# Hybrid attention and state-space block on one core: a PSUM copy moved ahead in the last wide pair of tiles, and the step-size chain split by sequence, with the second sequence's series on GpSimd

### Which function is being tuned?

```python
# attention: 16 heads of 8 channels, with relative positions, causal
atten = jax.nn.softmax(qk - mask, axis=-1)
out = jnp.einsum('bhnm,bhmd->bhnd', atten, vx).transpose(0, 2, 1, 3).reshape(b, n, d)
...
# mixer: 32 heads, chunks of 64 tokens
zxbcdt = u @ W_in
xBC = zxbcdt[..., DI:DI + CONV_DIM]
dt = jax.nn.softplus(zxbcdt[..., -NH:] + dt_bias)
A = -jnp.exp(A_log)
xBC = jax.nn.silu(_causal_dwconv(xBC, conv_w, conv_b))
...
y = _ssd(x * dt[..., None], A * dt, Bh, Ch)     # uses cumsum(A * dt) in each chunk
```

### What was edited?

In attention, for the pair of tiles 14 and 15 of each head, VectorE copies the transposes of tile 10 before it starts on the maxima of tile 14, not between those of 14 and 15. In the mixer the step sizes are computed by sequence: TensorE makes the raw steps of sequence 0 ahead of the first convolution matmul; VectorE runs the whole chain of sequence 0 on tiles half as wide, and of sequence 1 the bias, |raw|, 2 + e and its reciprocal; GpSimd does the remaining 17 steps of sequence 1. ScalarE's exponential is one for each sequence. The cumulative sums of sequence 1 wait for GpSimd.

```diff
 
             def step(it, m):
                 early = m % 2 and m % TILES >= WIDE
+                copy_first = m % TILES // 2 == TILES // 2 - 1
+                if m % 2 == 0 and copy_first:
+                    turned_copy(it, m - TURN)
                 if due(it, m) and not early:
                     row_max(it, m)
                 if m % 2:
                     if due(it, m - PV) and ends_head(m - PV):
                         out_copy(it, (m - PV) // TILES)
-                    if due(it, m - TURN - 1):
+                    if due(it, m - TURN - 1) and not copy_first:
                         turned_copy(it, m - TURN - 1)
                     if due(it, m) and early:
                         row_max(it, m)
...
     cum_g = cum_parts.rearrange("(g b) r n -> g b r n", g=G)
     LNS, FFNS, TURNED = 2, 2, 3
     SERIES = [1 / k for k in range(11, 1, -2)]
-    DT_STEPS = GB + 9 + len(SERIES)
-    DT_ABS = GB + 1
+    DT_STEPS = 10 + len(SERIES)
+    DT_ABS = 2
+    DTV_STEPS = 4
+    POOL_STEPS = 7 + 2 * len(SERIES)
     HALF = SH // 2
     CG = CONV // P
...
         cv_ok, tap_ok, cvd_ok, sl_ok = sem("c_conv_in"), sem("c_last_tap"), sem("c_conv_step"), sem("c_conv_done")
         z_ok, zc_ok = sem("c_z"), sem("c_z_done")
         dt_ok, dts_ok, dte_ok = sem("c_dt_raw"), sem("c_dt_step"), sem("c_dt_exp")
+        dtv_ok, dtp_ok = sem("c_second_dt_step_by_vector"), sem("c_second_dt_step_by_pool")
         cu_ok, dec_ok, cT_ok = sem("c_sums"), sem("c_decays"), sem("c_sums_turned")
         ch_ok, cr_ok, cm_ok, cl_ok = sem("c_sum_high"), sem("c_sum_rest"), sem("c_sum_middle"), sem("c_sum_low")
         cst_ok, cl_in = sem("c_sum_parts_stored"), [sem(f"c_sum_rows_in{b}") for b in range(GB)]
...
                     for b in range(GB):
                         add_weighed(0, b)
                     pool.wait_ge(wn_ok, WN_STEPS)
+                    def dt_step(i):
+                        b = 1
+                        pool.wait_ge(dtp_ok, g * POOL_STEPS + i)
+                        if i == 0:
+                            pool.wait_ge(dtv_ok, g * DTV_STEPS + 4)
+                            ins = nc.gpsimd.tensor_tensor(dz[:, b, :], dz[:, b, :], de[:, b, :], ALU.mult)
+                        elif i == 1:
+                            ins = nc.gpsimd.tensor_tensor(dz2[:, b, :], dz[:, b, :], dz[:, b, :], ALU.mult)
+                        elif i == 2:
+                            ins = nc.gpsimd.tensor_scalar(dp[:, b, :], dz2[:, b, :], 1 / 13, SERIES[0], ALU.mult, ALU.add)
+                        elif i < 1 + 2 * len(SERIES):
+                            if i % 2:
+                                ins = nc.gpsimd.tensor_tensor(dp[:, b, :], dp[:, b, :], dz2[:, b, :], ALU.mult)
+                            else:
+                                ins = nc.gpsimd.tensor_scalar(dp[:, b, :], dp[:, b, :], SERIES[i // 2 - 1], None, ALU.add)
+                        elif i == 1 + 2 * len(SERIES):
+                            ins = nc.gpsimd.tensor_tensor(dp[:, b, :], dp[:, b, :], dz2[:, b, :], ALU.mult)
+                        elif i == 2 + 2 * len(SERIES):
+                            ins = nc.gpsimd.tensor_scalar(dp[:, b, :], dp[:, b, :], 1.0, 2.0, ALU.add, ALU.mult)
+                        elif i == 3 + 2 * len(SERIES):
+                            ins = nc.gpsimd.tensor_tensor(dp[:, b, :], dp[:, b, :], dz[:, b, :], ALU.mult)
+                        elif i == 4 + 2 * len(SERIES):
+                            ins = nc.gpsimd.tensor_scalar(raw[:, b, :], raw[:, b, :], 0.0, None, ALU.max)
+                        elif i == 5 + 2 * len(SERIES):
+                            ins = nc.gpsimd.tensor_tensor(dt[:, b, :], dp[:, b, :], raw[:, b, :], ALU.add)
+                        else:
+                            ins = nc.gpsimd.tensor_tensor(dA[:, b, :].rearrange("p (t h) -> p t h", h=SH), dt[:, b, :].rearrange("p (t h) -> p t h", h=SH),
+                                                          w.a[:, :].unsqueeze(1).to_broadcast([P, NT, SH]), ALU.mult)
+                        ins.then_inc(dtp_ok, 1)
+
                     for b in range(GB):
                         out_bias(b)
+                    for i in range(POOL_STEPS):
+                        dt_step(i)
                     decayed(0)
                     mixed(0)
                     decayed(1)
...
                     def x_dt(p):
 
                         b, t = divmod(2 * p, NT)
+                        if b:
+                            dve.wait_ge(dtp_ok, g * POOL_STEPS + POOL_STEPS)
+                        else:
+                            dve.wait_ge(dts_ok, g * DT_STEPS + DT_STEPS)
                         dve.wait_ge(tx_ok, g * GT // 2 + p + 1)
                         nc.vector.tensor_tensor(xd[:, 2 * p:2 * p + 2, :].rearrange("p n (h d) -> p (n h) d", d=SP_),
                                                 bank[X_BANK[p]].rearrange("p (h d) -> p h d", d=SP_),
                                                 dt[:, b, t * SH:(t + 2) * SH].unsqueeze(2).to_broadcast([P, 2 * SH, SP_]), ALU.mult).then_inc(xd_ok, 1)
 
                     def dt_step(i):
-
-
-                        if i >= GB:
+                        b = 0
+                        if i == 0:
+                            dve.wait_ge(dt_ok, g * GB + 1)
+                        else:
                             dve.wait_ge(dts_ok, g * DT_STEPS + i)
-                        k = i - GB
-                        if i < GB:
-                            dve.wait_ge(dt_ok, g * GB + i + 1)
-                            ins = nc.vector.tensor_tensor(raw[:, i, :].rearrange("p (t h) -> p t h", h=SH), bank[i][:, 0:W].rearrange("p (t h) -> p t h", h=SH),
+                        if i == 2:
+                            dve.wait_ge(dte_ok, g * GB + 1)
+                        if i == 0:
+                            ins = nc.vector.tensor_tensor(raw[:, b, :].rearrange("p (t h) -> p t h", h=SH), bank[b][:, 0:W].rearrange("p (t h) -> p t h", h=SH),
                                                           w.dtb[:, :].unsqueeze(1).to_broadcast([P, NT, SH]), ALU.add)
-                        elif k == 0:
-                            ins = nc.vector.scalar_tensor_tensor(out=da[:, :, :], in0=raw, scalar=-1.0, in1=raw, op0=ALU.mult, op1=ALU.max)
-                        elif k == 1:
-                            dve.wait_ge(dte_ok, g + 1)
-                            ins = nc.vector.tensor_scalar(dp[:, :, :], de[:, :, :], 2.0, None, ALU.add)
-                        elif k == 2:
-                            ins = nc.vector.reciprocal(dz[:, :, :], dp[:, :, :])
-                        elif k == 3:
-                            ins = nc.vector.scalar_tensor_tensor(out=dz[:, :, :], in0=dz[:, :, :], scalar=2.0, in1=de[:, :, :], op0=ALU.mult, op1=ALU.mult)
-                        elif k == 4:
-                            ins = nc.vector.scalar_tensor_tensor(out=dz2[:, :, :], in0=dz[:, :, :], scalar=0.25, in1=dz[:, :, :], op0=ALU.mult, op1=ALU.mult)
-                        elif k == 5:
-                            ins = nc.vector.tensor_scalar(dp[:, :, :], dz2[:, :, :], 1 / 13, None, ALU.mult)
-                        elif k < 6 + len(SERIES):
-                            ins = nc.vector.scalar_tensor_tensor(out=dp[:, :, :], in0=dp[:, :, :], scalar=SERIES[k - 6], in1=dz2[:, :, :], op0=ALU.add, op1=ALU.mult)
-                        elif k == 6 + len(SERIES):
-                            ins = nc.vector.scalar_tensor_tensor(out=dp[:, :, :], in0=dp[:, :, :], scalar=1.0, in1=dz[:, :, :], op0=ALU.add, op1=ALU.mult)
-                        elif k == 7 + len(SERIES):
-                            ins = nc.vector.scalar_tensor_tensor(out=dt[:, :, :], in0=raw, scalar=0.0, in1=dp[:, :, :], op0=ALU.max, op1=ALU.add)
+                        elif i == 1:
+                            ins = nc.vector.scalar_tensor_tensor(out=da[:, b, :], in0=raw[:, b, :], scalar=-1.0, in1=raw[:, b, :], op0=ALU.mult, op1=ALU.max)
+                        elif i == 2:
+                            ins = nc.vector.tensor_scalar(dp[:, b, :], de[:, b, :], 2.0, None, ALU.add)
+                        elif i == 3:
+                            ins = nc.vector.reciprocal(dz[:, b, :], dp[:, b, :])
+                        elif i == 4:
+                            ins = nc.vector.scalar_tensor_tensor(out=dz[:, b, :], in0=dz[:, b, :], scalar=2.0, in1=de[:, b, :], op0=ALU.mult, op1=ALU.mult)
+                        elif i == 5:
+                            ins = nc.vector.scalar_tensor_tensor(out=dz2[:, b, :], in0=dz[:, b, :], scalar=0.25, in1=dz[:, b, :], op0=ALU.mult, op1=ALU.mult)
+                        elif i == 6:
+                            ins = nc.vector.tensor_scalar(dp[:, b, :], dz2[:, b, :], 1 / 13, None, ALU.mult)
+                        elif i < 7 + len(SERIES):
+                            ins = nc.vector.scalar_tensor_tensor(out=dp[:, b, :], in0=dp[:, b, :], scalar=SERIES[i - 7], in1=dz2[:, b, :], op0=ALU.add, op1=ALU.mult)
```

(48 more changed lines are left out.)

### What did one profiled run look like?

One profiled execution on the slowest core, in us unless ns is written; L12 is line 12 of the kernel. 1 busy time (PEld: TensorE's weight loads), 2 busy tenths in 40 slices (PEclk: granted clock), 3 DMA queues, 4 the chain that ended last, 5 costly groups with the idle time before them and its releaser, 6 DMA issues. The chain is left out here.

```text
span 647.3 us, 22689 instructions
## 1 busy us (share of the span) xinstructions
PE 532.1 (82%) x9068; PEld 359.9 (56%) x9068; DVE 444.7 (69%) x1623; ACT 343.4 (53%) x739; POOL 193.5 (30%) x169
## 2 busy tenths in 40 slices
PE   3516899999999898998999677888969878889695
PEld 2314666666666666676666553545646435456462
DVE  6522666666667565766766458787976888879767
ACT  2422566565666554666656532658742426587323
POOL 4016302233212233211330233105842331058422
PEclk9866999999999999999999979899996998999969
DMA  8984433244443244442340180000000100000001
GB/s 190 273 222 111 114 84 92 78 122 121 111 104 86 67 122 121 111 105 74 86 114 4 35 211 1 1 17 22 4 1 2 32 1 1 17 22 4 3 1 33
DMA packets 40346, 47.17 MB, mean 73 GB/s; under 512 B 7105, under 2 KB 31937, under 8 KB 40257
## 3 DMA queue, kind: packets, MB, share of 16 engines
q1 hardware_dynamic: 40256, 45.85, 27.5%
HBM read 38.63 MB, written 7.21 MB: 71 GB/s over the span
## 5 line engine op out<-in xcount | busy, mean ns | idle before, releaser
L673 PE MATMUL psum<-rel,qd 128*32 128x256 f32 (+9 forms) x2048 | 127.8, 347 | 25.1 <-DMA qs<-q_parts 19.3
L520 POOL TENSOR_TENSOR qd<-qr,cst 128x512 f32<-128x512 f32 (+1 forms) x32 | 76.0, 2375 | 207.1 <-DMA qr<-q_late 159.3
L630 ACT ACTIVATE pt<-psum 128x128 f32<-128x128 f32 (+3 forms) x128 | 55.9, 437 | 94.2 <-PE psum L718 94.2
L718 PE MATMUL psum<-cst,pr 128*128 128x128 f32 x640 | 98.2, 284 | 0.4 <-DVE pt L582 0.4
L576 DVE TENSOR_REDUCE negm<-psum 128x1 f32<-128x32 f32 (+9 forms) x160 | 52.5, 339 | 40.7 <-PE psum L697 31.9
L673 PEld LDWEIGHTS psum<-rel,qd 128*32 128x32 f32 x2048 | 46.4, 110 | 56.4 <-issue 28.1
L718 PEld LDWEIGHTS psum<-cst,pr 128*128 128x128 f32 x640 | 67.7, 140 | 17.5 <-issue 13.3
L582 DVE COPY pt<-psum 128x128 f32<-128x128 f32 (+3 forms) x128 | 62.3, 486 | 20.1 <-PE psum L718 19.2
L686 PE MATMUL psum<-ks,qs 96*32 96x32 bf16 (+15 forms) x1024 | 74.1, 282 | 0.0
L624 ACT ACTIVATE pr<-psum,negm 128x32 f32<-128x32 f32 (+9 forms) x160 | 56.1, 405 | 14.2 <-DVE negm L576 13.4
L1568 PE MATMUL psum<-ex_sb,c_xnT 128*128 128x512 f32 x128 | 60.4, 623 | 2.8 <-DVE res L1112 2.5
(11 more groups left out here) (190 smaller groups left out, 911.8 us busy)
## 6 DMA issues: line engine op xcount, KB each, us to landing
qr<-q_late SPq DMA_DIRECT2D x16, 768.0 KB, 6.9
rel<-in_relx SPq DMA_DIRECT2D x16, 272.0 KB, 6.8
qr<-q_late SPq DMA_DIRECT2D x16, 256.0 KB, 4.2
q_parts<-qpt SPq DMA_DIRECT2D x12, 256.0 KB, 4.6
qs<-q_parts SPq DMA_DIRECT2D x16, 192.0 KB
cum_l<-in_head_sel SPq DMA_DIRECT2D x8, 384.0 KB, 7.1
qs<-q_parts SPq DMA_DIRECT2D x16, 128.0 KB
k_parts<-kpt SPq DMA_DIRECT2D x12, 128.0 KB, 5.0
```

Source lines behind the costliest of these rows:

```text
L520: nc.gpsimd.tensor_tensor(qd[i][:, blocks, :].rearrange("p k (b a) -> p b k a", a=QB), qr[i][:, :, :].rearrange("p b (k a) -> p b k a", a= ...
L630: nc.scalar.activation(pt[t][:, :, r, :], t_bank[m % T_BANKS][:, 0:(t + 1) * P].rearrange("p (j m) -> p j m", m=P), ACT.Copy).then_inc(ev[ ...
L673: last = nc.tensor.matmul(to[row:row + 32, 0:hi - lo], qd[i][:, first // QB, 32 * c:32 * c + 32], rel[i][:, N - first + lo:N - first + hi] ...
L718: last = nc.tensor.transpose(t_bank[m % T_BANKS][:, j * P:(j + 1) * P], pr[n][:, j * P:(j + 1) * P], ident)
```

### What were the times without the change?

| | before |
|---|---|
| median of 3 runs | 650.73 us (648.75 to 652.83) |
| the profiled execution's own time | 649.05 us |
| its span | 647.3 us |
| PE busy | 532.1 us (82%) |
| DVE busy | 444.7 us (69%) |
| ACT busy | 343.4 us (53%) |
| POOL busy | 193.5 us (30%) |
| mean granted clock of TensorE | 0.949 |

### Faster or slower?

New time over old: 1.0148, so slower.

The changed kernel took 659.82 us (median of 4 runs, 657.44 to 664.75) beside 649.74 us for the kernel before (median of 4 runs): ratio 1.0148, 95% interval 1.0093 to 1.0202. Run again on another chip with ten runs it took 655.27 us beside 649.93 us, ratio 1.0117 (1.0079 to 1.0155). It is slower, by a little over 1%. Ratios are taken from fast executions alone, without those that fell in a slower state of the chip, so they need not be the quotient of the medians beside them.

What follows compares the result with a forecast made beforehand. TensorE was taken to set the pace in attention, with the mixer's loss coming from sums waiting for GpSimd. With 6.6 us off and 3.4 us on, 650.7 - 3.2 = 647.5 us, between 643 and 652.5 us.

Steps and rivals of the forecast that it cites:

- The mixer's term: In the mixer, sequence 1's later sums were to cost 1.7 us a group, 3.4 us for two.
- attention's gain: In attention, VectorE's earlier copy was to let the value products start sooner: 0.41 us a head, 6.6 us in all.
- find room: In attention, the maxima were to come up to 0.75 us later, and what needs them has that much room.
- Sequence 0 gains little: In the mixer, sequence 0 was to be ready about 4 us earlier, its path to the log decays gaining about 0.4 us.
- Sequence 1's delay: In the mixer, sums begun at 425.84 us were to wait for GpSimd until 428.8 us; about 2.2 us arrive behind the taps.
- 0.7 us of slack: At the mixer's log decays, which had waited 1.31 us for the transfer, some 0.7 us was taken as slack.
- The start: In the mixer's first group, GpSimd's seventeen steps for sequence 1 were to start from about 420 us.
- The chain: GpSimd's seventeen steps in the mixer, 0.52 us each with the hand-over, were to end near 428.8 us.
- The rival that was named: GpSimd's mixer steps don't shrink with width: 17 of 0.78 us add 8.8 us, 656.3 us; slower by over 1%: chance 0.08.

### Why was the prediction wrong?

Forecast were 647.5 us and a range of 643 to 652.5 us, from 6.6 us gained in attention and 3.4 us lost in the mixer. Measured were 659.82 us, and 655.27 us in the repeat. The mixer's term was sized at little more than a third of what it is (3.4 us for 9.4 us), and attention's gain was a little smaller than forecast and does not always arrive in full. Why the first four runs have a median 4.5 us above the repeat's is not shown.

**The main cause.** The second sequence's step sizes now come from a chain of 17 small steps on GpSimd that starts only when VectorE has ended the first sequence's chain. Counted from the norm's last step ahead of the mixer, they are ready after 26.6 us where both sequences' had been ready after 18.8 us. TensorE stands still 5.5 us for them in each of the two groups, and the convolution matmul, ScalarE's copies and VectorE's last three tap chains come behind that wait. The stage from norm to first log decays grew from 34.2 to 38.7 us and from 33.7 to 38.7 us. With 8 of the 17 steps left out and all else of the change kept, it took 34.6 and 33.9 us, and the kernel took 647.62 us, ratio to the kernel before 0.9939 (0.9895 to 0.9982). That shows the cause: 9.4 us of loss in the two stages shrink to 0.5 us.

**Attention: mechanism right, size a little too high.** Foreseen was that the value products, the matmuls of probabilities with values, would wait for ScalarE's copy in place of VectorE's and gain 0.41 us a head, the time between the ends of the two copies. They do wait for ScalarE's, but the wait fell from 0.79 to 0.46 us, by 0.33 us: the products start 0.15 us behind ScalarE's copy and had started 0.06 us behind VectorE's. A head that nothing else holds up took 18.59 us before and 18.26 us after, so the move is worth 5.3 us over 16 heads where 6.6 us were forecast; the products' idle time fell by 5.2 us in all. In a trace of the changed kernel without a half-clock stretch in attention fifteen heads ran 6.2 us shorter, which is 0.41 us a head only by luck, as that trace also lacks a pause of 1.57 us that the kernel before had. In the first trace the clock was at its lower level once within attention, and attention ended 3.4 us earlier. Run alone, the move took 647.52 us, ratio 0.9898 (0.9825 to 0.9972). That the maxima, forecast up to 0.75 us later, find room also held: ScalarE waits 8.4 us more for them (11.7 us for 3.3 us), and 8.6 of the products' 9.1 us of idle time are ended by ScalarE's copy, which stands ahead of those maxima's exponentials.

**Sequence 0 gains little.** Nearly right. The prediction had the first sequence's steps done 4 us earlier and 0.4 us of that reach the log decays. They were done 15.9 us after the norm where it had been 18.8 us, 2.9 us earlier, and none of that arrived: TensorE was busy with a convolution, as foreseen, and began the first sequence's sums 18.96 us after the norm where it had been 18.81 us.

**Sequence 1's delay: the term that missed.** The prediction let GpSimd start 15.8 us and the sums 24.6 us behind the norm; they came after 17.1 and 26.6 us. Of the 3.0 us by which the sums would be late it let 2.2 us arrive behind the taps, took 0.7 us of slack off, which leaves 1.5 us, and put 1.7 us a group without saying where the 0.2 us come from. Measured were 4.45 and 4.93 us. In the first group three things were too small:
- The start: 1.3 us. The first sequence's raw steps, moved ahead of the first convolution matmul, took 1.89 us and the convolution matmul behind them 2.06 us, both at the lower clock, so the first taps began 7.67 us behind the norm, not 5.96 us. With the raw steps put back, 0.8 and 1.3 us of the stages returned in one pair of traces, 1.0 and 1.3 us in the next, and the kernel took 652.13 us beside 655.27 us on the same chip.
- The chain: 9.41 us for 17 steps, 0.55 us each with the hand-over, where 0.52 us had been estimated, 0.6 us in all.
- The clock behind the wait, which the prediction did not have: the sums took 1.91 us at half clock for 1.06 us, 0.85 us.

1.7 + 1.3 + 0.6 + 0.85 = 4.45 us; with the prediction's own 1.5 us in place of 1.7 us some 0.2 us are left over. The second group's 4.93 us were not split up. The trace by itself has it so: the sums start 4.99 us later behind the norm, take 0.85 us more, and 1.39 us are given back. Of these about 0.7 us is the slack that was forecast: ScalarE's last convolution output was ready at 437.57 us before, 0.85 us ahead of the log decays, which then waited for the transfer, and is now ready only 0.19 us ahead of them. The other 0.7 us lie between the sums and that output, where TensorE had waited 1.51 us for VectorE's taps before and has no such wait now.

The Trainium skill, "TensorE: Matmul & The Clock Gate", section "What's actually happening", has it that "the default state is throttled, and activity releases the throttle". The trace agrees: TensorE had no matmul from 421.99 to 427.52 us, and the granted clock was 0.50 from 424.6 to 431.4 us; with the chain shortened, so that its longest wait in that stretch was 1.42 us, the clock was 1.00.

**The rival that was named** had the steps take as long as twice the width, 0.78 us each. They did not: two-input steps took 0.45 us for 128 columns, and the 17 steps 9.41 us, not 13.3 us. That the rival's 656.3 us lies close to the repeat's 655.27 us is chance: the loss is the forecast 1.7 us a group and the three smaller terms above, not the rival's.

**Splitting cost time on VectorE too.** With both chains on VectorE and none of the steps on GpSimd the kernel took 658.54 us, ratio 1.0090, with stages of 37.4 and 38.3 us. Half the width is not half the time: 0.29 us for 128 columns where 256 took 0.43 us. The Trainium skill, "GPSIMD Engine Reference", section "Engine selection", puts two-input elementwise work at about twice as slow on GpSimd as on VectorE. Here the same step of 128 columns took 0.45 us on GpSimd and 0.29 us on VectorE, 1.6 times.

**The half-clock stretch in attention** follows a pause of TensorE early in a head, near 212 us. Of the seven traces that have the moved copy, four show a pause of 1.83 to 2.13 us there, and in all four the granted clock then falls to 0.50 for some 3 us; one has a pause of 1.57 us and two have none, and their clock stays at 1.00, as it does in the one trace of before, with 1.57 us. So the stretch does not come out of unbroken work. What stays open is what TensorE waits for there, and whether the moved copy makes that pause longer.

### What carries over to other kernels?

A chain of dependent small steps that is split and handed to a slower engine is to be sized by when its last result is wanted, not by the busy time it takes off the full engine: here GpSimd worked 9.4 us in each group, VectorE's busy time fell by 0.8 us in all, and three engines were held up. The hand-over is harmless if the chain ends before its result is wanted: with 9 steps in place of 17 it cost 0.5 us in both groups together. Moving the consumer back in program order is the other way, which no run here tried. And a wait of TensorE can cost more than its length, as what follows it may run at half clock: 0.85 us more for the eight matmuls behind this one.

### What did the hardware show that was not expected?

- In the four traces with GpSimd's chain of 17 steps TensorE waited 5.3 to 5.5 us for it in each group, and all eight times the sums behind it took 1.9 us for 1.06 us. In a trace with both chains on VectorE two waits of 2.8 and 1.78 us, with little work between, were followed by the same 1.89 us. A wait's price is read with the granted clock of the stretch behind it.
- Ten runs of one kernel spread from 651.55 to 660.98 us on one chip. Two traces of the same kernel had spans of 655.6 and 649.8 us, with a mean granted clock of 0.925 and 0.932: the longer one had a half-clock stretch in attention, where fifteen heads took 3.0 us more, and one between the mixer's groups, where 1.97 us were lost, and the other had neither. A difference of 2 us between kernels is read from matching milestones in the traces sooner than from medians.
- On GpSimd a one-input step with constants took 0.53 to 0.62 us in most places but 0.30 us in others at the same 128 columns, more than the 0.45 us of a two-input step. No run here isolates why.
